# A recurrent attention layer of 64 tiles: a loop of three turns written out as straight code

**Trace summary.** The page is one execution under the profiler, slowest core; times in us unless marked ns, Lnnn a source line. Parts: engine busy times, 40 slices in busy tenths (PEclk is TensorE's granted clock), DMA queues, the critical chain, the costliest instruction groups (busy, mean ns, idle before and its releaser), DMA issues. The chain is left out here.

```text
span 2558.0 us, 99413 instructions
## 1 busy us (share of the span) xinstructions
PE 2339.4 (91%) x44225; PEld 1488.6 (58%) x44225; DVE 1899.9 (74%) x3499; ACT 1702.1 (67%) x1973; POOL 1216.7 (48%) x984
## 2 busy tenths in 40 slices
PE   5999999989999998999999737899999999999986
PEld 3677767766667776776777614444444444444442
DVE  5777767767777776777777537788888888888871
ACT  4666566655666665666666314688888888888874
POOL 5566656656656665666666311333333333333331
PEclk8999999999999999999999867999999999999998
DMA  2000000000000000000000010001100001000000
GB/s 49 13 13 13 11 12 12 13 14 11 12 12 13 13 12 14 11 13 12 13 12 23 25 30 5 23 23 34 32 27 27 27 27 32 23 23 28 18 20 16
DMA packets 73837, 48.46 MB, mean 19 GB/s; under 512 B 8075, under 2 KB 69174, under 8 KB 73398
## 3 DMA queue, kind: packets, MB, share of 16 engines
q1 hardware_dynamic: 73398, 41.95, 5.7%
HBM read 32.77 MB, written 8.39 MB: 16 GB/s over the span
## 5 line engine op out<-in xcount | busy, mean ns | idle before, releaser
L1080 DVE TENSOR_REDUCE b_nm<-b_ps 128x2 f32<-128x1024 f32 (+2 forms) x352 | 385.5, 1120 | 73.7 <-PE b_ps L1483 72.8
L518 PE MATMUL a_ps<-a_wqkv,a_xnT 128*128 128x512 f32 x768 | 385.1, 625 | 2.5 <-issue 1.8
L1316 ACT ACTIVATE b_PT<-b_ps 128x1024 f32<-128x1024 f32 (+1 forms) x384 | 325.0, 881 | 40.1 <-PE b_ps L1504 38.7
L1200 POOL TENSOR_SCALAR_AFFINE_SELECT b_PT<-b_PT 128x768 f32<-128x768 f32 x128 | 137.9, 1077 | 382.2 <-ACT b_PT L1316 382.2
L391 POOL TENSOR_TENSOR a_rc<-a_rc,a_rn 128x1024 f32<-128x1024 f32 x128 | 304.1, 2376 | 32.8 <-DVE a_rn L295 32.8
L348 DVE TENSOR_TENSOR a_mem<-a_ps,a_mem 128x1040 f32<-128x1040 f32 x128 | 158.9, 1241 | 194.4 <-PE a_ps L596 194.4
L542 PE MATMUL a_ps<-a_mem,a_sT 64*32 64x65 f32 x16384 | 215.6, 226 | 30.2 <-issue 26.0
L542 PEld LDWEIGHTS a_ps<-a_mem,a_sT 64*32 64x32 f32 x16384 | 179.9, 106 | 63.2 <-issue 47.8
L462 ACT ACTIVATE a_kT<-a_ps 64x1024 f32<-64x1024 f32 x128 | 130.2, 1018 | 109.7 <-PE a_ps L506 109.0
L518 PEld LDWEIGHTS a_ps<-a_wqkv,a_xnT 128*128 128x128 f32 x768 | 134.1, 194 | 112.9 <-issue 100.9
L319 DVE STREAM_TRANSPOSE a_pT<-a_pn 32x512 f32<-32x512 f32 x256 | 179.3, 700 | 3.5 <-POOL a_pn L404 0.9
(11 more groups left out here) (160 smaller groups left out, 5368.5 us busy)
## 6 DMA issues: line engine op xcount, KB each, us to landing
b_w<-in_L_ffn_w_dram SPq DMA_DIRECT2D x64, 256.0 KB, 3.1
a_xin<-in_L_attn_a_x_dram SPq DMA_DIRECT2D x64, 64.0 KB
a_xres<-in_L_attn_a_x_dram SPq DMA_DIRECT2D x64, 64.0 KB
x_dram<-a_xout SPq DMA_DIRECT2D x64, 64.0 KB
b_x<-x_dram SPq DMA_DIRECT2D x16, 256.0 KB, 2.9
out_dram<-b_x SPq DMA_DIRECT2D x16, 256.0 KB, 2.5
a_wqkv<-in_L_attn_a_w_qkv_dram SPq DMA_DIRECT2D x4, 256.0 KB, 5.6
b_QT<-b_mT SPq DMA_DIRECT2D x64, 12.0 KB
```

Source lines behind the costliest of these rows:

```text
L518: last = nc.tensor.matmul(ps[:, b0 + j, :], xnT[:], wq[:, c:c + 512], start=True, stop=True)
L1080: nc.vector.tensor_reduce(nm[:, 0, c, h:h + 2 * np_].rearrange("p (h b) -> p b h", b=2), S, AX.X, ALU.max, negate=True).then_inc(s_Sc[half ...
L1316: nc.scalar.activation(PT[:, G % 2, h:h + 2, PT_AT[k]:PT_AT[k] + w], ps[:, b0:b0 + 2, 0:w], ACT.Exp, scale=float(DB) ** -0.5).then_inc(s_T ...
```

**Timings so far.**

| what | value |
|---|---|
| median of 3 runs | 2555.96 us (2552.23 to 2567.09) |
| the profiled execution's own time | 2559.7 us, span 2558.0 us |
| TensorE (PE) busy over the span | 2339.4 us, 91% |
| VectorE (DVE) busy | 1899.9 us, 74% |
| ScalarE (ACT) busy | 1702.1 us, 67% |
| GpSimd (POOL) busy | 1216.7 us, 48% |
| instructions | 99413 |
| PE busy from 1000 to 1250 us | 240.00 us of 250, granted clock 1.00 |

**Computes.**

```python
HEADS, DIM_HEAD, SEG = 16, 64, 32
x = x + attn_a(layernorm(x), ...)
...
qkv = xn @ w_qkv
q, k, v = jnp.split(qkv, 3, axis=-1)
qr, kr = (rope(q, pos), rope(k, pos))
...
def step(carry, inp):
    mem, z = carry
    q_s, k_s, v_s, qn_s, kn_s = inp
    scores = jnp.einsum('bhnd,bhmd->bhnm', q_s, k_s) * SCALE
    scores = jnp.where(mask, scores, -jnp.inf)
    sdpa = jnp.einsum('bhnm,bhmd->bhnd', jax.nn.softmax(scores, axis=-1), v_s)
    sq = elu1(qn_s)
    num = jnp.einsum('bhnk,bhkv->bhnv', sq, mem)
    den = jnp.einsum('bhnk,bhk->bhn', sq, z)[..., None]
    out = beta * num / (den + 1e-06) + (1.0 - beta) * sdpa
    sk = elu1(kn_s)
    prev_v = jnp.einsum('bhnk,bhkv->bhnv', sk, mem) / jnp.einsum('bhnk,bhk->bhn', sk, z)[..., None]
    mem = mem + jnp.einsum('bhnk,bhnv->bhkv', sk, v_s - prev_v)
    z = z + sk.sum(axis=2)
    return ((mem, z), out)
```

**Change tried.** The loop with its body of 20 tiles is gone; all iterations from -4 to 63 are written out, on all engines that use this function. In them the tile's number is now an integer and no register's value. SyncE's loop stays.

```diff
@@ -147,7 +147,6 @@
         X_BANK, SCORE_BANK, OUT_BANK = 5, 1, 4
         READ_NUM_BANK, READ_PREV_BANK, UPDATE_BANK, ATTEND_BANK = 0, 4, 0, 2
         AHEAD = 4
-        SEGS = 5
@@ -175,12 +174,7 @@
                         do(t, tg, ts, *args)
                 iteration(stage, i)
 
-            for i in range(-AHEAD, 0):
-                step(i, i % NG, i // NG)
-            with eng.Fori(0, (NSEG - 1) // SEGS) as r:
-                for k in range(SEGS * NG):
-                    step(r * (SEGS * NG) + k, k % NG, r * SEGS + k // NG)
-            for i in range(NT - NG, NT):
+            for i in range(-AHEAD, NT):
                 step(i, i % NG, i // NG)
```

**Forecast.** The prediction took TensorE to bound the first layer; its pauses (5.7 us), VectorE's through a_mem (3.2) and slower matmuls (3.0) sum to 11.9 us, perhaps a microsecond more. It forecast 2543 us, 8 times in 10 between 2531 and 2557.

**Outcome.** Change in run time: -0.6%.

| | median | lowest to highest | runs |
|---|---|---|---|
| before | 2555.89 us | 2546.69 to 2567.09 | 7 |
| after | 2540.82 us | 2528.86 to 2543.57 | 7 |

The straight code is faster by 15.1 us: the ratio to the kernel before is 0.994, with a 95% interval of 0.9915 to 0.9965. The profiled execution took 2543.57 us, with a span of 2541.8 us.

The account below looks back on a forecast made before the run.

Parts of the forecast that it names:

- TensorE bounds the first layer, and its own pauses are paid in full: First layer, 64 tiles at some 22 us: TensorE's two idle stops before the scores, 5.7 us together, lie on the path.
- VectorE's pauses reach TensorE through the memory tile: At the two jumps: VectorE's 5.8 us idle before a_xhat reaches TensorE through a_mem, 3.2 us for the two.
- Slower matmuls behind a pause: TensorE's transposes and neighbours after each jump run slower, apparently at a lowered clock: an estimated 1.5 us a jump, 3.0 summed.
- Waits on constants in place of registers: Waits in the written-out tiles: may give a microsecond more, since they are mostly hidden under running matmuls.
- The supply of instructions stays as it is: TensorE's mid-group pauses without a releaser, 23.4 us in 26 before line 542, taken as instruction supply, stay without the loop.
- the strongest way to the other side: Supply worsens without the loop: 0.9 us pauses once a tile, 38 more, 34 us, for 2578 us; slower overall given 0.11.
- The sum: Gain from removing the two jumps on each engine: 5.7 + 3.2 + 3.0 = 11.9 us, perhaps a microsecond more.

**Why the prediction was right, and the term that was too small.**

The change wrote out a loop of three turns with 20 tiles each, and the kernel went from 2555.89 to 2540.82 us, 15.1 us faster (ratio 0.994, 95% interval 0.9915 to 0.9965). The main cause is the two backward jumps that each engine no longer makes: with 20 tiles in the loop's body a jump stopped TensorE and VectorE for about 2.9 us each, and TensorE, which sets the pace at 21.2 us a tile, pays for its own stops and for VectorE's. In the trace before, the two tiles around each jump took 7.0 and 7.1 us more than two undisturbed ones. With the loop cut into fifteen turns, 14 jumps in place of 2 and the same tiles, the kernel took 2631.64 us, 6.3 us for each added jump; that includes pauses that the short turns bring at other places.

**TensorE bounds the first layer, and its own pauses are paid in full.** Right. The trace before had 5.7 us of TensorE's idle time at the two jumps, none of it is left, and the loop taken off TensorE alone gained 9.2 us by the medians (2555.41 to 2546.17) and 2.0 to 11.8 us by the interval of the ratio. The prediction had 5.7 us of pause and 3 us of slower matmuls for this, 8.7 us. At the jumps of a kernel with the loop on TensorE alone the tiles were 10.4 us longer.

**VectorE's pauses reach TensorE through the memory tile, for 3.2 us.** The path was right and the term somewhat small. With the loop kept on the other three engines alone, VectorE's two pauses (5.6 us) showed up as 3.7 us of TensorE's waiting for a_mem, and the two tiles with these waits were 4.5 us longer than undisturbed ones. The loop taken off those three engines gained more than that, 8.6 us by the medians (2555.41 to 2546.81) and 6.1 to 14.3 us by the interval of the ratio. In the profiled executions the rest lies in tiles without a jump: TensorE's mid-group pauses before the memory reads were 20.0 us against 23.4. Why these are fewer there is open.

**Slower matmuls behind a pause, some 1.5 us a jump.** Right in kind, and the term that was too small. In the kernel before, PE over the tile ahead of each jump and the tile behind it, and over an undisturbed tile (stretch, its length, busy time, granted clock):

```profile
501.71:528.09 26.38, 21.47 (x551) 1.00 0.05 12
528.09:552.33 24.24, 22.57 (x551) 0.93 0.05 13
951.72:978.25 26.53, 21.43 (x552) 1.00 0.05 12
978.25:1002.62 24.37, 22.57 (x550) 0.93 0.04 13
1090.50:1111.69 21.19, 20.75 (x552) 1.00 0.05 13
```

The two tiles took 50.6 and 50.9 us in place of 42.4; less the mid-group pauses in them (1.22 and 1.36 us) a jump cost 7.0 and 7.1 us, 14.1 in all. The pauses and the waits for a_mem are 8.9 us of it, so 5.2 us are left for this term, where the prediction put 3.0. Behind a jump PE was busy for 1.8 us more than in the undisturbed tile, at a mean granted clock of 0.93 in place of 1.00; the transposes there took 1.97 us against 1.09. In the tile ahead of the jump it was busy for 0.7 us more at a clock of 1.00, which the prediction didn't have and whose cause is open.

**Waits on constants in place of registers give about a microsecond.** Not seen. With registers kept on VectorE, ScalarE and GpSimd in fifteen turns of 4 tiles, and TensorE straight, the kernel took 2538.69 us, no slower than without any register. For TensorE the registers weren't tried apart from its jumps.

**The supply of instructions stays as it is.** Right in the main. That these pauses are the supply was only assumed, and the trace bears it out: of TensorE's pauses of over 0.5 us without a releaser in the straight kernel, 22 from 60 to 1410 us, each ends 1.2 to 1.6 us after a packet of instructions has landed. Before the memory reads they were 23.4 us in 26 before and 28.0 us in 28 after, so the strongest way to the other side, such a pause in every tile, did not come, but 4.6 us of the gain went back here. With 128 empty instructions ahead of TensorE's code the time was 2539.11 us, but the pauses and the fetches stood at the same matmuls, so whether the place of the code matters is not shown. The pauses fall in other tiles after the change, and so single stretches of the two traces can't be compared: at the 43rd tile the new kernel was ahead by 20.05 us, 20 tiles later by 9.87, and at the end by 16.2.

**The sum.** It gave 11.9 us and perhaps one more, and 15.1 were measured. The forecast came close partly by luck, as it left out two shares that nearly cancel. At the jumps the trace has 14.1 us and not 11.9. Of these 4.5 were lost again up to the 63rd tile, in step with the 4.6 us of added mid-group pauses: of the lead of 9.87 us there, 0.3 stood already at the first tile. Another 3 to 4 us were gained at the end of the first layer, where three mid-group pauses of TensorE (1.54, 2.04 and 0.68 us) became one of 0.88; that these come from the place of the code behind the loop is argued from the trace and not shown. This account is of one profiled execution of each kernel.

**What to carry to other kernels.**

On an engine that runs dense code, look for idle time without a releaser at the first line of a loop's body: it repeats once a turn, so its price here was some 5 to 7 us for each jump of TensorE, and it is little as long as turns are few and long (here 2 jumps in 2556 us made 0.6%, 14 made 3.6%, 2631.64 over 2540.82). Look at the packets of the instruction queues as well: they tell such a stop from others, and an engine whose short body isn't fetched again hardly pays (VectorE 0.3 us a jump). An engine off the critical path can bring the same pause to the one on it, so write out or keep the loops of all engines and not that of the busiest alone. Don't read such a gain from one stretch of two traces where other pauses move about; change the number of jumps.

**What was not expected of the hardware.**

**A jump is cheap where the body is short in instructions.** VectorE's jump cost 2.9 us with a body of 20 tiles, 755 instructions in the trace, and 0.3 us with one of 4 tiles, 159. Against the straight kernel, VectorE, ScalarE and GpSimd together fetched 17 packets of instructions more with the long body (84 against 67) and 29 fewer with the short one (38). TensorE's jump cost some 2.4 us in pause on average even with 4 tiles, which are some 4300 matmuls and weight loads (33379 + 33368 in the 1340 us from 60 to 1400 of the straight kernel, at 21.7 us a tile, make 1080 a tile). The Trainium skill, in "Runtime: NRT & Kernel Launch" under "Instruction fetch mechanics", says that a taken branch to a page of instructions that isn't resident makes the engine fetch it before it can go on, and gives the resident memory of most engines as 512 instructions and that of TensorE as 2048. By that rule, the trace agrees: 755 lie above the one, 159 below it, and 4300 above the other, and TensorE fetched 23 packets more with 14 jumps (373 against 350).

**Jumps close together bring pauses elsewhere.** By the medians fourteen jumps of TensorE alone, 4 tiles apart, cost 6.6 us each (2633.68 against 2540.82) and two, 20 tiles apart, 3.0 us each (2546.81 against 2540.82). At its own place a jump costs about the same in both: the two tiles around it were 4.8 us longer in the one and 5.1 and 5.3 in the other, other pauses taken off. What differs is those other pauses: with fourteen jumps the ones before the memory reads rose from 28.0 us in 28 to 64.6 us in 47, and with two they fell from 26.0 us in 27 to 20.0 in 18. Why they do is open.

**Straight code stops too.** TensorE fetched 265 packets of instructions, 16 KB each, in 1350 us of the straight kernel, and it stood idle without a releaser for over 0.5 us behind 22 of them. Before the memory reads alone such pauses make 28.0 us in 28, of up to 2.5 us. They come where the engine runs through its code fast: 64 matmuls and 64 weight loads of the memory reads pass in 0.86 us, and a packet takes 1.1 us in the mean. The same section of the Trainium skill says that crossing from one block of instructions to the next is mostly hidden. By that rule, the trace agrees for some nine packets in ten, and the pauses of the rest make some 1% of the kernel's time. The pauses stand at fixed places of the code: before the change the pause of 1.22 us at 546.69 us, 18.6 us behind the first jump with 3 matmuls left in its group, came again at 996.99 us, 18.7 us behind the second, with 1.36 us and again 3 matmuls left.
